# A four-layer graph network on one core: the constants' phase joined to the first node phase, sums of the 64-feature layer kept in two halves, thirteen row-fetched tiles a queue

**Profile.** The page is one execution under the profiler, slowest core; times in us unless marked ns, Lnnn a source line. Parts: engine busy times, 40 slices in busy tenths (PEclk is TensorE's granted clock), DMA queues, the critical chain, the costliest instruction groups (busy, mean ns, idle before and its releaser), DMA issues. The chain is left out here.

```text
span 5339.3 us, 107982 instructions
## 1 busy us (share of the span) xinstructions
PE 4632.9 (87%) x25603; PEld 3568.3 (67%) x25603; DVE 3945.2 (74%) x8645; ACT 1987.0 (37%) x3745; POOL 3383.1 (63%) x3489
## 2 busy tenths in 40 slices
PE   5999999999995888888885488888876899999793
PEld 4888888888775888888884466666655566666431
DVE  5999999999874888888788555555556677777673
ACT  3767666666534655555554200000003000000470
POOL 2677777777516767676640477777764777777473
PEclk8999999999996988888897799999987999999896
DMA  6333333333334555555535533333336111111243
GB/s 198 116 104 103 104 102 106 101 105 103 94 122 126 130 126 125 127 126 126 126 82 160 170 112 112 112 111 110 107 106 168 38 37 39 39 35 29 61 116 108
DMA packets 460843, 563.49 MB, mean 106 GB/s; under 512 B 213296, under 2 KB 331364, under 8 KB 460288
## 3 DMA queue, kind: packets, MB, share of 16 engines
q0 software_dynamic: 153728, 372.39, 25.9%
q1 hardware_dynamic: 292985, 173.79, 12.2%
q10 hardware_dynamic: 13640, 11.88, 0.9%
HBM read 505.12 MB, written 59.42 MB: 106 GB/s over the span
## 5 line engine op out<-in xcount | busy, mean ns | idle before, releaser
L507 POOL DMA_INDIRECT l_rows<-tmp_tab,l_idx x832 | 882.0, 1060 | 377.8 <-issue 252.2
L1217 POOL DMA_INDIRECT l_rows<-tmp_tab,src_sb x832 | 789.7, 949 | 335.0 <-issue 235.8
L1971 POOL DMA_INDIRECT l_rows<-tmp_tab,src_sb x793 | 749.8, 946 | 247.3 <-issue 236.6
L2267 POOL DMA_INDIRECT l_rows<-tmp_tab,src_sb x695 | 656.4, 944 | 235.5 <-issue 202.0
L805 PE MATMUL l_psw<-l_fw,l_ssp 128*128 128x256 f32 x3328 | 763.1, 382 | 0.0
L805 PEld LDWEIGHTS l_psw<-l_fw,l_ssp 128*128 128x128 f32 x3328 | 615.9, 190 | 154.0 <-issue 77.3
L1537 PE MATMUL l_psa<-l_sel,l_rows 128*128 128x128 f32 x3328 | 605.7, 311 | 52.4 <-DVE acc L1437 51.1
L2370 PE MATMUL l_found<-l_tabs,l_hot 128*128 128x384 f32 (+1 forms) x1872 | 650.6, 501 | 0.0
L1537 PEld LDWEIGHTS l_psa<-l_sel,l_rows 128*128 128x128 f32 x3328 | 511.9, 220 | 69.3 <-DVE acc L1437 56.1
L2118 PE MATMUL l_psa<-l_sel,l_rows 128*128 128x128 f32 x3248 | 436.7, 289 | 129.7 <-DVE l_sel L1983 48.6
L1437 DVE TENSOR_TENSOR acc<-acc,l_psa 128x384 f32 x832 | 460.5, 553 | 104.3 <-DVE acc L1430 9.8
(11 more groups left out here) (368 smaller groups left out, 7962.1 us busy)
## 6 DMA issues: line engine op xcount, KB each, us to landing
l_rows<-tmp_tab,src_sb POOLq DMA_INDIRECT x2320
l_edge<-in_edge_t SPq DMA_DIRECT2D x104, 256.0 KB
l_own<-tmp_tab ACTq DMA_DIRECT2D x1280, 1.0 KB
l_own<-tmp_tab SPq DMA_DIRECT2D x1280, 1.0 KB
l_own<-tmp_tab ACTq DMA_DIRECT2D x1280, 0.2 KB
l_own<-tmp_tab SPq DMA_DIRECT2D x1280, 0.2 KB
tmp_x<-n_X SPq DMA_DIRECT2D x39, 512.0 KB
n_X<-in_x SPq DMA_DIRECT2D x26, 512.0 KB
```

The lines of the kernel that those rows point to most:

```text
L507: nc.gpsimd.indirect_dma_start(out=rows[r][:, t, :], out_offset=None, in_=table[:, :], in_offset=bass.IndirectOffsetOnAxis(ap=idx[q][:, j: ...
L1217: nc.gpsimd.indirect_dma_start(out=rows[r][:, j, :], out_offset=None, in_=dram["tab1"][:, :], in_offset=bass.IndirectOffsetOnAxis(ap=sh["s ...
L1971: nc.gpsimd.indirect_dma_start(out=rows[g % ROWS][:, t, :], out_offset=None, in_=table[:, :], in_offset=bass.IndirectOffsetOnAxis(ap=sh["s ...
L2267: nc.gpsimd.indirect_dma_start(out=rows[g % ROWS][:, t, :], out_offset=None, in_=table[:, :], in_offset=bass.IndirectOffsetOnAxis(ap=sh["s ...
```

**Old kernel.**

| what | before |
|---|---|
| time, median of 3 runs (lowest to highest) | 5339.54 us (5337.13 to 5340.34) |
| the profiled execution's own time / its span | 5341.28 us / 5339.3 us |
| granted TensorE clock, mean | 0.928 |
| busy share: PE, PEld, DVE, ACT, POOL | 87%, 67%, 74%, 37%, 63% |
| `edges_mean` gathers (L1971) | 793, mean 946 ns |
| `edges_gcn` gathers (L2267) | 695, mean 944 ns |
| first load of x issued, first statistics (`embed0`) | 9.29 us, 13.27 us |
| GpSimd gathers in 100 us: 3100 to 3900 / 4200 to 4900 | 80 or 81 / 78 to 81 |

**Reference program.**

```python
h = relu(layernorm(x))                       # before each layer
# 0: continuous filter: segment_sum(h[src] @ w1.T * filter(edge), dst), two dense layers
# 1: attention, 8 heads of 32: softmax over the edges of a destination, weighted segment_sum
# 2: mean of (h @ W + b)[src] over the edges of a destination
# 3: two graph convolutions, 64 features and then 2:
#    segment_sum(dinv[src] * dinv[dst] * (h @ W1)[src], dst) + b1 -> batch norm, relu
#    the same with W2 -> batch norm -> @ Wd + bd
```

**Change tried.**

- `constants` is no phase of its own. Its loads, iotas and casts are issued inside `embed0`, the loads of the edge indices at chunk 6, and the weights behind the first chunk of x. The sums of the first edge phase are cleared in thirteen parts instead of four.
- `edges_gat`: ScalarE clears two planes of the sums before it waits for the setup; VectorE clears the third plane, behind the setup.
- `edges_mean`: 13 row-fetched tiles a queue instead of 10 (`BY_ROW`), so every 14 groups instead of every 18.
- `edges_gcn`: 13 instead of 10 as well, every 15 groups instead of every 20, with the mixes of three periods ahead of each instead of four. The window matmuls and the adds of a group's tiles use output rows 0 to 63 and 64 to 127 by turns, with two halves of sums (`halves`). ScalarE clears the upper half at the start of the phase.
- `edges_pairs`: TensorE adds the halves up by a matmul with `fold` (1 at rows j and j + 64), chunk by chunk, and VectorE's scaling reads the result from PSUM.

```diff
-def constants(nc, dram, sh):
...
@@ -414,11 +374,21 @@
+                    if c.n == 0:
+                        sp.dma_start(w[:, :, :], by_half(dram["w1_t"])).then_inc(w_in, 16)
...
+                sp.wait_ge(cols_in, 48)
...
+                nc.gpsimd.memset(sh["ident"][:, :], 0.0).then_inc(zeroed, 1)
+                pool.wait_ge(zeroed, 1)
+                nc.gpsimd.affine_select(out=sh["ident"][:, :], in_=sh["ident"][:, :],
+                                        compare_op=ALU.not_equal, fill=1.0, base=0,
+                                        pattern=[[-1, P]], channel_multiplier=1).then_inc(ident_done, 1)
+                nc.gpsimd.iota(iota_i[:, :], [[1, P]], base=0, channel_multiplier=0)
+                nc.gpsimd.iota(part_i[:, :], [[0, 1]], base=0, channel_multiplier=1).then_inc(made, 1)
@@ -443,24 +413,48 @@
+                def ranges():
+                    dve.wait_ge(made, 1)
+                    nc.vector.memset(sh["ones"][:, :], 1.0)
+                    nc.vector.tensor_copy(sh["iota"][:, :], iota_i[:, :])
+                    nc.vector.tensor_copy(sh["part"][:, :], part_i[:, :])
+                    nc.vector.tensor_scalar(pair_i[:, :], part_i[:, :], 1, None, ALU.logical_shift_right).then_inc(paired, 1)
+                    dve.wait_ge(paired, 1)
+                    nc.vector.tensor_copy(sh["pair"][:, :], pair_i[:, :])
+                def relative():
+                    dve.wait_ge(cols_in, 48)
+                    nc.vector.tensor_tensor(sh["rel"][:, :], sh["dst_sb"][:, :], base_b[:, :],
+                                            ALU.subtract).then_inc(rel_done, 1)
...
-                    if at(0) and isinstance(at(0).n, int) and at(0).n == 3:
+                    if at(0) and at(0).n == 2:
+                        ranges()
+                    if at(0) and at(0).n == 6:
...
+                    if at(0) and at(0).n == 9:
+                        relative()
...
-                        if isinstance(c.n, int) and 0 < c.n < PEEL:
-                            part = NW // (PEEL - 1)
-                            nc.vector.memset(acc[:, :, (c.n - 1) * part:c.n * part], 0.0).then_inc(cleared, 1)
...
+                        c = at(1)
+                        part = NW // CHUNKS
+                        nc.vector.memset(acc[:, :, c.n * part:(c.n + 1) * part], 0.0).then_inc(cleared, 1)
+                nc.vector.memset(sh["eps"][:, :], EPS).then_inc(eps_done, 1)
...
+                dve.wait_ge(rel_done, 1)
...
+                act.wait_ge(eps_done, 1)
@@ -474,13 +468,15 @@
-                pe.wait_ge(w_in, 16)
+                pe.wait_ge(ident_done, 1)
...
+                        if c.n == 0:
+                            pe.wait_ge(w_in, 16)
@@ -1222,11 +1218,11 @@
+                for k in range(KH):
+                    last = nc.scalar.activation(acc[:, k, :], sh["iota"][:, 0:1].to_broadcast([P, NW]), ACT.Copy)
+                last.then_inc(acc_zero, 1)
...
-                for k in range(PLANES):
-                    last = nc.scalar.activation(acc[:, k, :], sh["iota"][:, 0:1].to_broadcast([P, NW]), ACT.Copy)
-                last.then_inc(acc_zero, 1)
@@ -1340,6 +1336,8 @@
+                for k in range(KH, PLANES):
+                    nc.vector.memset(acc[:, k, :], 0.0).then_inc(tail_zero, 1)
@@ -1421,6 +1419,7 @@
+                        dve.wait_ge(tail_zero, PLANES - KH)
@@ -1852,7 +1851,7 @@
-    BY_ROW, PERIOD, FIRST, SLOTS = 10, 10, 20, 8
+    BY_ROW, PERIOD, FIRST, SLOTS = 13, 10, 20, 8
@@ -2131,7 +2130,7 @@
-    mine = [[g for g in range(21 + 2 * h, GROUPS, 4 * PERIOD)] for h in range(2)]
+    mine = [[g for g in range(21 + 2 * h, GROUPS, 3 * PERIOD)] for h in range(2)]
@@ -2245,7 +2244,7 @@
-                    for k in range(4 * i + 4, min(4 * i + 8, PERIODS)):
+                    for k in range(3 * i + 4, min(3 * i + 7, PERIODS)):
@@ -2253,6 +2252,7 @@
+                nc.scalar.activation(halves[H3:P, :], sh["iota"][H3:P, 0:1].to_broadcast([P - H3, NW]), ACT.Copy).then_inc(upper_zero, 1)
@@ -2282,10 +2282,13 @@
+                    if g == 0:
+                        dve.wait_ge(upper_zero, 1)
...
-                        a = acc[:, bass.ds(bases[t], P)]
-                        nc.vector.tensor_tensor(a, a, by_tile(g)[0:H3, t, :], ALU.add).then_inc(added, 1)
+                        lo = t % 2 * H3
+                        a = halves[lo:lo + H3, bass.ds(bases[t], P)]
+                        nc.vector.tensor_tensor(a, a, by_tile(g)[lo:lo + H3, t, :], ALU.add).then_inc(added, 1)
@@ -2387,7 +2390,8 @@
-                        last = nc.tensor.matmul(by_tile(g)[0:H3, t, :], left[:, 0:H3], sel[b][:, t, :], start=True, stop=True)
+                        lo = t % 2 * H3
+                        last = nc.tensor.matmul(by_tile(g)[lo:lo + H3, t, :], left[:, 0:H3], sel[b][:, t, :], start=True, stop=True)
@@ -2788,7 +2795,9 @@
-                    nc.vector.tensor_tensor(acc3[:, cols], acc3[:, cols], dinv_r[:, cols], ALU.mult).then_inc(scaled, 1)
+                    dve.wait_ge(folded, c + 1)
+                    nc.vector.tensor_tensor(acc3[:, cols], psv[0:H3, c % 2 * CN:(c % 2 + 1) * CN], dinv_r[:, cols],
+                                            ALU.mult).then_inc(scaled, 1)
@@ -2919,6 +2928,12 @@
+                pe.wait_ge(fold_done, 1)
+                for c in range(CHUNKS):
+                    if c >= 2:
+                        pe.wait_ge(scaled, c - 1)
+                    nc.tensor.matmul(psv[0:H3, c % 2 * CN:(c % 2 + 1) * CN], fold[:, :], halves[:, c * CN:(c + 1) * CN],
+                                     start=True, stop=True).then_inc(folded, 1)
@@ -3039,8 +3053,8 @@
-            edges_gcn(nc, dram, sh, acc3, dinv_r, block, keep_on, one_dst, cont, keep_long, long_row)
-            edges_pairs(nc, dram, sh, acc3, dinv_r, last_edge, has, dinv_c, keep_on, one_dst, cont, keep_long, long_row)
+            edges_gcn(nc, dram, sh, region[:, 0, :], dinv_r, block, keep_on, one_dst, cont, keep_long, long_row)
+            edges_pairs(nc, dram, sh, region[:, 0, :], acc3, dinv_r, last_edge, has, dinv_c, keep_on, one_dst, cont, keep_long, long_row)
```

More of the change, by code:

```diff
@@ L43 @@
 NP = CHUNKS * CN
-PEEL = 5
 PAD_DST = 6300
@@ L389, in embed0 @@
         base_r, rel_b = ph.sb("base_r", [P, TILES], I32), ph.sb("rel_b", [P, TILES], U8)
+        iota_i, base_b = ph.sb("iota_i", [P, P], I32), ph.sb("base_b", [P, TILES], I32)
+        part_i, pair_i = ph.sb("part_i", [P, 1], I32), ph.sb("pair_i", [P, 1], I32)
+        eps_done, made, zeroed, ident_done = ph.sem("eps_done"), ph.sem("made"), ph.sem("zeroed"), ph.sem("ident_done")
+        cols_in, paired, rel_done = ph.sem("cols_in"), ph.sem("paired"), ph.sem("rel_done")
         rel_made = ph.sem("rel_made")
@@ L402, in _ @@
             def _(sp):
-                sp.dma_start(w[:, :, :], by_half(dram["w1_t"])).then_inc(w_in, 16)
                 def step(at):
-                    if isinstance(at(0).n, int) and at(0).n == 2:
+                    if at(0).n == 6:
+                        sp.dma_start(sh["src_sb"][:, :], dram["src_cols"][:, :]).then_inc(cols_in, 16)
+                        sp.dma_start(sh["dst_sb"][:, :], dram["dst_cols"][:, :]).then_inc(cols_in, 16)
+                        sp.dma_start(base_b[:, :], dram["dst_cols"][0:1, :].broadcast_to([P, TILES])).then_inc(cols_in, 16)
+                    if at(0).n == 3:
                         for i in range(3):
@@ L1150, in edges_gat @@
         S = ph.sem
-        acc_zero = S("acc_zero")
+        acc_zero, tail_zero = S("acc_zero"), S("tail_zero")
         loaded, setup, link_p = S("loaded"), S("setup"), S("link_p")
@@ L2120, in _, with edges_gcn @@
                     last.then_inc(win_done, 1)
-def edges_gcn(nc, dram, sh, acc, dinv_r, block, keep, one, cont, keep_long, long_row):
+def edges_gcn(nc, dram, sh, halves, dinv_r, block, keep, one, cont, keep_long, long_row):
     DEEP, BUFS = 5, 3
@@ L2160, in edges_gcn @@
         runs_in, bytes_done, bytes_out, dinv_in = (S(n) for n in ("runs_in", "bytes_done", "bytes_out", "dinv_in"))
-        cleared_l, dst_in, linked = S("cleared_l"), S("dst_in"), S("linked")
+        cleared_l, dst_in, linked, upper_zero = S("cleared_l"), S("dst_in"), S("linked"), S("upper_zero")
         long_in, long_done = S("long_in"), S("long_done")
@@ L2592, in _, with edges_pairs @@
                 unrolled(step)
-def edges_pairs(nc, dram, sh, acc3, dinv_r, last_edge, has, dinv_c, keep, one, cont, keep_long, long_row):
+def edges_pairs(nc, dram, sh, halves, acc3, dinv_r, last_edge, has, dinv_c, keep, one, cont, keep_long, long_row):
     W = NT * OC
@@ L2639, in edges_pairs @@
         psg = ph.ps("psg", NB * RUN)
+        fold = ph.sb("fold", [P, H3])
         S = ph.sem
+        fold_done, folded = S("fold_done"), S("folded")
         link, tab_mm, setup, w_in = S("link"), S("tab_mm"), S("setup"), S("w_in")
@@ L2776, in _ @@
                 ch = Chain(dve, link)
```

(2 more changed lines are left out.)

**Forecast.** SyncE's thirteen row-fetch turns were taken to limit the 64-feature edge layer. The terms 64 - 5 - 15 - 14 + 4 = +34 us gave 5373 us, range 5350 to 5390, with chance 0.80 of slower.

**After the run.** New time over old: 1.006, so slower.

| | before | after |
|---|---|---|
| time, median of 3 runs (lowest to highest) | 5339.54 us (5337.13 to 5340.34) | 5369.89 us (5368.33 to 5373.81) |
| ratio to before, 95% interval | | 1.006 (1.0046 to 1.0073) |
| span of the profiled execution, granted clock | 5339.3 us, 0.928 | 5371.7 us, 0.919 |

What follows compares the result with a forecast made beforehand.

Steps and rivals of the forecast that it cites:

- The fetches pace the 64-feature layer, +64 us: 64-feature edge layer: SyncE's thirteen turns of 69.5 us, due every 63 us, become the limit; +64 us.
- The overlapped halves and the six gathers fewer are hidden behind the fetches: 64-feature edge layer: TensorE's halves may overlap and six gathers of about 1.25 us go, but both stay hidden.
- Mean layer, 13 tiles: -5 us: Mean layer: a 66.2 us turn just covered by 14 groups; six gathers fewer give 7 us, 2 lost to lateness.
- Joined constants and spread clears: -15 us: Kernel start: first load 8.6 us sooner, and clears over thirteen chunks let TensorE start sooner still; -15 us.
- Attention layer's clears: -14 us: Attention layer: ScalarE's 17.0 us clear no longer precedes its first select; the sixteenth gather limits the start; -14 us.
- The fold: +4 us: Before the batch norm: the fold adds a start and perhaps a slow TensorE; +4 us.
- These four parts together: -30 us: The terms for mean layer (-5 us), kernel start (-15 us), attention layer (-14 us) and fold (+4 us).
- the counter-case: 64-feature layer: SyncE issues rows quicker, fetches stay hidden, gathers limit; -15 us there, about 5292 us whole; faster: chance 0.12.

**Why the prediction was right, and where it was not.**

**The main cause.** In the 64-feature layer SyncE issues 128 one-row DMAs for each row-fetched tile, at 63.4 us a tile, and is occupied for 69.5 us a turn with the loads between. The change asks for a tile every 15 groups, instead of every 20, and the rest of the layer can do 15 groups in 62 us when the rows are in time (859.8 us from the first to the last gather over 208 groups, in the kernel with two rows in each DMA). The queue became the limit of the layer: 967.1 us instead of 903.3. With the tiles back at ten a queue and all else of the change kept, the kernel took 5281.9 us against 5369.9 us, the layer 876.2 us; with thirteen tiles but two rows in each DMA (half the DMAs and the same bytes, every second row not the one needed) it took 5270.5 us, the layer 868.5 us, and TensorE no longer waited for fetched rows. So the thirteen tiles cost 90.9 us in that layer (967.1 - 876.2) where, fetched in time, they would have saved 7.7 us (876.2 - 868.5).

**The sum, term by term.**

- *The fetches pace the 64-feature layer, +64 us.* Right in kind and size: +63.8 us. A turn was put at 69.5 us; turns of 69.4 to 70.1 us were measured. The last fetched tile was forecast 64 us late; counted from the layer's start it came 63.6 us late (887.1 us into the layer in before's trace, 950.7 us in after's).
- *The overlapped halves and the six gathers fewer are hidden behind the fetches.* Right: with all matmuls and adds put back into the lower half, and thirteen tiles, the kernel took 5371.5 us, the layer 968.4 us.
- *Mean layer, 13 tiles: -5 us.* -3.7 us for the layer and its node phase in the changed kernel, and -5.7 to -7.5 us in the four other kernels that were run, which have the same code there. SyncE's 65.6 us a turn just fits into 14 groups (66.3 us: 787 gathers, the last issued 985.3 us after the first, over 208 groups); TensorE waited for row-fetched tiles six times, 37.6 us in all, which GpSimd, with 0.6 us of waits for them, did not feel. No run changed this part alone.
- *Joined constants and spread clears: -15 us.* The first load of x went out 7.9 us sooner, where 8.6 us had been put down; -13.9 us up to the first edge phase in the changed kernel, -11.2 to -14.0 us in the four others; no run isolates it.
- *Attention layer's clears: -14 us.* -16.8 us with its node phase (-13.8 to -20.0 us in the four others); 12.0 us of them (37.1 - 25.1) lie ahead of the first copy of gathered values, where they were expected. The rest was not traced to a cause, nor were the 2.4 us of the first edge phase.
- *The fold: +4 us.* +5.7 us for the last phase in the changed kernel; in the four others, which all have the fold, that phase took 364.3 to 365.6 us against 361.2 us, +3.1 to +4.4 us.
- *These four parts together: -30 us.* With ten tiles a queue and the sums in one half, which leaves only them, the kernel ran 31.9 us faster than the kernel before. Right in sum, though the single terms are read from traces and not from runs of their own.

**The step that missed** is the size in the counter-case. The prediction also priced how the change could have come out faster: "SyncE issues rows quicker than these rows show", the layer then left to the gathers, -15 us there and "about 5292 us" in all (its own terms add up to 5294.5 us). With the row DMAs halved in number, which makes that case, the layer lost 34.9 us (903.3 - 868.5) and the kernel took 5270.5 us. The prediction does not say what its 15 us is made of. The parts that the traces show are: gathers 1.277 us apart before (first at 4075.46, last of 695 at 4961.55) and 1.250 us apart once TensorE no longer holds them, 18.6 us; six gathers fewer, 7.5 us; and the stretch from the last gather to the end of the layer, 16.6 us before and 8.0 us then, 8.5 us. The first and the last part belong to the halves: with ten tiles a queue the gathers were 1.250 us apart and that stretch 8.0 us with the halves in use, 1.277 us and 16.3 us without. That the stretch is shorter because TensorE and VectorE are less behind when the gathers end is a reading of this, not shown by itself. The miss did not touch the forecast, since in the changed kernel the fetches hide all three.

**Why the halves help TensorE.** The window matmuls before (timeline, both fences), one group alone and two groups in a row:

```profile
4939.98 1.09 PE L2390 MATMUL l_psa<-l_sel,l_rows 128*64 128x128 f32 x8
...
4946.46 1.96 PE L2390 MATMUL l_psa<-l_sel,l_rows 128*64 128x128 f32 x16
```

and in the changed kernel:

```profile
4486.05 1.09 PE L2394 MATMUL l_psa<-l_sel,l_rows 128*64 128x128 f32 x16
...
4993.82 0.66 PE L2394 MATMUL l_psa<-l_sel,l_rows 128*64 128x128 f32 x8 [0.50 <-DVE l_sel L2279]
```

A second group adds 0.87 us in the first pair and 0.43 us in the second: with output rows 0 to 63 and 64 to 127 by turns, two matmuls run at once. The granted clock was 1.00 around the first three of these lines; 1.96 us is what 77 of the 78 double groups took before, and 1.09 us what all 73 took in the changed kernel. The Trainium skill, "TensorE: Matmul & The Clock Gate", section "Why this matters for your kernels", states this for narrow outputs: each output is put at PSUM partitions of a column group of its own, and three tiles with 32 output rows and 512 columns then ran 2.38 times as fast. The trace agrees in kind, with 2.0 times for two tiles of 64 rows and 128 columns in float32 (0.87 / 0.43).

**What to carry to other kernels.**

Work that is moved to an idle-looking queue must be priced by the queue's own occupation, start to start of its turns with everything else it issues, and set against the time that the rest takes for one turn; the busy rows of a page do not show it, the queue's timeline does. Two parts of one change can have opposite signs: here the halves were worth 24.5 us and stayed invisible until the fetches were back at ten a queue. When a limit moves, price the tail behind it anew as well; of the 34.9 us that this layer lost once its fetches were in time and its halves in use, the tail was 8.5 us.

**What the runs showed of the hardware.**

- A DMA of one row, its address from a register, occupies SyncE's queue for 0.495 us (128 in 63.4 us) and ScalarE's for 0.48 us (128 in 61.4 us), although the trace gives the DMA instruction only 0.225 us and the move ahead of it 0.029 us. A DMA of two rows, 256 bytes each, costs the same 0.496 us (64 in 31.74 us).
- Float32 matmuls with 64 output rows overlap two at a time when they alternate between output rows 0 to 63 and 64 to 127, weight loads included: 0.054 us for one instruction in steady work instead of 0.109 us (0.43 and 0.87 us for eight).
- In the changed kernel TensorE's granted clock in the 64-feature layer was 0.88 to 0.95 in the stretches of 100 us from 4200 us on, where the engine stood still for 7 to 14 us at each of SyncE's fetches; with ten tiles a queue and the halves it was 0.97 to 1.00 from 4200 to 4900 us. Behind the stall of 10.3 us that ended at 4434.05 us it was 0.50 (the level of 1.2 GHz) from 4434 to 4436 us and 1.00 (2.4 GHz) from 4440 us on, and the look-up of 16 instructions in between took 6.47 us instead of 5.54 us.
